# Window attention with exponentials one quarter later and a patch convolution on 32-row tiles

## The edit

In attention, ScalarE takes the exponential of the quarter before instead of the current one, the query product and its copy move from the second to the third quarter, and VectorE's division goes behind the subtraction. The steps of the text layer are placed at other points of the quarters, with the waits that this needs. In the opening, the pixels lie on 128 partitions in four groups of 32, the convolution's weights are repeated four times, and the 16 products become four rounds of four products on tiles of 32 rows.

```diff
--- before.py
+++ after.py
@@ -598,15 +598,19 @@
                                           start=(half == 0), stop=(half == 1))
                     m.then_inc(pv_mm, 2)
 
-                def text_read(k, j):
+                def text_read(k, s):
                     base = layer_base(k)
-                    if base is not None:
-                        pe.wait_ge(text.step, CREDIT + base + (text.EXP if j else text.LOG))
-                    elif last_norm(k):
-                        if j:
-                            pe.wait_ge(text.final, CREDIT + 2)
-                        else:
-                            pe.wait_ge(text.step, CREDIT + TL * text.STEPS + text.LOG)
+                    if base is None and not last_norm(k):
+                        return
+                    b = TL * text.STEPS if base is None else base
+                    if s == 2:
+                        pe.wait_ge(text.step, CREDIT + b + text.CENTRE)
+                    if s == 3:
+                        pe.wait_ge(text.step, CREDIT + b + text.LOG)
+                    if s == 6 and base is not None:
+                        pe.wait_ge(text.step, CREDIT + b + text.EXP)
+                    if s == 7 and base is None:
+                        pe.wait_ge(text.final, CREDIT + 2)
 
                 def projection(c, q_row):
                     pe.wait_ge(o_out, CREDIT + 2 * (BC + c + 1))
@@ -625,14 +629,15 @@
                         return
                     b = TL * text.STEPS if base is None else base
                     if s == 1:
-                        pe.wait_ge(q_out, CREDIT + BC + c + 2)
+                        pe.wait_ge(k_out, CREDIT + BC + c + 2)
                         pe.wait_ge(text.step, CREDIT + b + text.ADD)
                         pe.matmul(gp[:, 0:TT], core.ones128[:, :], text.x[:, :], start=True, stop=True).then_inc(text.step, 1)
                     if s == 2:
+                        pe.wait_ge(q_out, CREDIT + BC + c + 2)
                         pe.wait_ge(text.step, CREDIT + b + text.SQUARE)
                         pe.matmul(gp[:, 0:TT], core.ones128[:, :], text.sq[:, :], start=True, stop=True).then_inc(text.step, 1)
                     if s == 5 and base is not None:
-                        pe.wait_ge(q_out, CREDIT + BC + c + 2)
+                        pe.wait_ge(k_out, CREDIT + BC + c + 2)
                         pe.wait_ge(text.weights, 16 * (6 * blk + k))
                         pe.wait_ge(text.step, CREDIT + b + text.AFFINE)
                         pe.matmul(gp[:, 0:TT], text.w[:, 0:TD], text.h[:, :], start=True, stop=True)
@@ -663,22 +668,26 @@
                         transposes(cb, qb)
                     if q == 0 and not is_first(c):
                         v_products(j, c, 1, None)
-                    if q == 1 and ahead:
+                    if q == 2 and ahead:
+                        text_read(k, 4 * j + 2)
                         q_product(1 - j, c + 1)
                     if q == 3 and not is_first(c):
-                        text_read(k, j)
+                        text_read(k, 4 * j + 3)
                         projection(c - 1, c + 1 if ahead else None)
                     if q < 3:
                         score(j, c, q + 1)
                     elif ahead:
                         score(1 - j, c + 1, 0)
+                    if q == 1:
+                        text_steps(k, 4 * j + 1, c)
                     if behind:
                         values(jb, cb, qb)
                     if q == 3 and ahead:
                         v_products(1 - j, c + 1, 0, None if is_first(c) else c - 1)
                     if q == 0 and ahead:
                         k_product(1 - j, c + 1)
-                    text_steps(k, 4 * j + q, c)
+                    if q == 2:
+                        text_steps(k, 4 * j + 2, c)
 
                 def finish():
                     for q in (2, 3):
@@ -750,12 +759,12 @@
                     if s == 3:
                         act.wait_ge(text.step, CREDIT + b + text.VAR)
                         act.activation(text.lg[:, :], gp[:, 0:TT], ACT.Ln, bias=core.eps[:, :]).then_inc(text.step, 1)
-                    if s == 6 and base is not None:
+                    if s == 5 and base is not None:
                         act.wait_ge(text.step, CREDIT + b + text.GATES)
                         act.activation(text.ex[:, 0:2 * TT], gp[:, 0:2 * TT], ACT.Exp, scale=-1.0)
                         act.activation(text.sq[:, :], gp[:, 0:TT], ACT.Relu)
                         act.activation(text.ex[:, 2 * TT:3 * TT], gp[:, TT:2 * TT], ACT.Exp).then_inc(text.step, 1)
-                    if s == 6 and base is None:
+                    if s == 5 and base is None:
                         act.wait_ge(text.final, CREDIT + 1)
                         act.activation(text.logits, gp[:, 0:2 * TXT].rearrange("p (b t) -> p b t", t=TXT),
                                        ACT.Copy).then_inc(text.final, 1)
@@ -771,7 +780,16 @@
                     if s == 4:
                         act.wait_ge(text.step, CREDIT + b + text.LOG)
                         act.activation(text.rs[:, :], text.lg[:, :], ACT.Exp, scale=-0.5).then_inc(text.step, 1)
-                    if s == 5:
+                    if s == 7 and base is not None:
+                        act.wait_ge(text.step, CREDIT + b + text.PLUS1)
+                        act.activation(text.ex[:, :], text.ex[:, :], ACT.Ln).then_inc(text.step, 1)
+
+                def text_affine(k, s):
+                    base = layer_base(k)
+                    if base is None and not last_norm(k):
+                        return
+                    b = TL * text.STEPS if base is None else base
+                    if s == 4:
                         gamma, beta = ((text.final_gb[:, 0:1], text.final_gb[:, 1:2]) if base is None else
                                        (text.w[:, 2 * TD:2 * TD + 1], text.w[:, 2 * TD + 1:2 * TD + 2]))
                         if base is not None:
@@ -779,9 +797,6 @@
                         act.wait_ge(text.step, CREDIT + b + text.SCALE)
                         act.activation(text.h[:, :], text.sc[:, :], ACT.Identity, scale=gamma,
                                        bias=beta).then_inc(text.step, 1)
-                    if s == 7 and base is not None:
-                        act.wait_ge(text.step, CREDIT + b + text.PLUS1)
-                        act.activation(text.ex[:, :], text.ex[:, :], ACT.Ln).then_inc(text.step, 1)
 
                 def text_gates(k, s):
                     base = layer_base(k)
@@ -800,32 +815,42 @@
                     vt_copy(0, 0, 0)
                     vt_copy(0, 0, 1)
 
+                def quarter_before(c, q):
+                    return (c - 1, 3) if q == 0 else (c, q - 1)
+
                 def slot(k, j, c, q):
                     cb, qb = two_before(c, q)
                     behind = not (is_first(c) and q < 2)
                     ahead = not is_last(c)
-                    text_from_bank(k, 4 * j + q)
+                    if q == 3:
+                        text_from_bank(k, 4 * j + 3)
                     if q % 2 == 0 and not is_first(c):
                         reciprocals(c - 1, q // 2)
                     if behind:
                         pt_copy(cb, qb, 0)
                         pt_copy(cb, qb, 1)
-                    text_steps(k, 4 * j + q)
                     if q == 0 and not is_first(c):
                         vt_copy(j, c, 1)
-                    if q == 1 and ahead:
+                    if q == 2 and ahead:
                         q_copies(1 - j, c + 1)
                     if q == 3 and not is_first(c):
                         proj_copy(1 - j, c - 1)
-                    exponential(c, q)
+                    text_steps(k, 4 * j + q)
+                    if not (is_first(c) and q == 0):
+                        exponential(*quarter_before(c, q))
                     if q == 0 and ahead:
                         k_copy(1 - j, c + 1)
+                    if q == 0:
+                        text_affine(k, 4 * j)
+                    if q == 1:
+                        text_from_bank(k, 4 * j + 1)
                     if q == 3 and ahead:
                         vt_copy(1 - j, c + 1, 0)
                     text_gates(k, 4 * j + q)
 
                 def finish():
                     reciprocals(NCH - 1, 0)
+                    exponential(NCH - 1, 3)
                     for q in (2, 3):
                         pt_copy(NCH - 1, q, 0)
                         pt_copy(NCH - 1, q, 1)
@@ -873,19 +898,19 @@
                     dve.tensor_tensor(text.xc[:, :], text.x[:, :], gp[:, 0:TT], ALU.subtract).then_inc(text.step, 1)
 
                 def text_scan(k, s):
-                    if s != 0 or layer_before(k) is None:
+                    if s != 1 or layer_before(k) is None:
                         return
                     dve.wait_ge(text.step, CREDIT + layer_before(k) + text.INPUT)
```

(43 more changed lines are left out.)

## The program it belongs to

```python
h = conv_general_dilated(x, pe_w, (4, 4), 'VALID') + pe_b             # opening
# _swin_block, twice, the second with shifted windows
h = _layernorm(x, n1g, n1b); xw = _window_partition(h)                # 7x7 windows, 8 heads of 8
q, k, v = split(xw @ qkv_w.T + qkv_b)
attn = einsum('bhnd,bhmd->bhnm', q * SCALE, k) + rpb[rpi] (+ mask)
attn = softmax(attn)
o = einsum('bhnm,bhmd->bhnd', attn, v) @ proj_w.T + proj_b
x = shortcut + _window_reverse(o)
x = x + gelu(_layernorm(x) @ w1.T + b1) @ w2.T + b2
# text, 12 layers
x = x + min_gru(layernorm(x, ln_g[i], ln_b[i]), W[i])
```

## The kernel as it stood

| what | value |
|---|---|
| median of three executions | 2084.3 us (2081.73 to 2085.55) |
| profiled execution, its own time | 2087.09 us |
| its span in the trace | 2085.3 us |
| busy: PE / DVE / ACT / POOL | 1688.7 / 1337.6 / 1370.2 / 1163.8 us |
| score products of the first attention begin / end | 98.8 / 354.3 us |
| score products of the second attention begin / end | 498.9 / 757.5 us |
| DVE bias, maximum, subtraction of one quarter (mean of one) | 974, 970, 975 ns |
| ACT exponential of one quarter; one of two copies of the transposes | 858 ns; 589 ns |

### One profiled run, no edit

One profiled execution on the slowest core, in us unless ns is written; L12 is line 12 of the kernel. 1 busy time (PEld: TensorE's weight loads), 2 busy tenths in 40 slices (PEclk: granted clock), 3 DMA queues, 4 the chain that ended last, 5 costly groups with the idle time before them and its releaser, 6 DMA issues. The chain is left out here.

```text
span 2085.3 us, 43433 instructions
## 1 busy us (share of the span) xinstructions
PE 1688.7 (81%) x15300; PEld 668.1 (32%) x15300; DVE 1337.6 (64%) x1920; ACT 1370.2 (66%) x2705; POOL 1163.8 (56%) x1334
## 2 busy tenths in 40 slices
PE   7598888796988878977777777787766595899999
PEld 3255555223555542322222222222211121233333
DVE  3377777324777753288999999999999515211121
ACT  5577777665777766686777667677665476555554
POOL 3656554316666633169999999999998604000000
PEclk9899999898999989977677667666675799999999
DMA  2000000000000000047566456556554000000000
GB/s 74 3 5 5 8 5 3 1 1 4 5 8 5 5 2 1 1 113 164 112 137 138 111 135 139 113 129 140 119 124 97 20 1 1 5 9 12 12 12 16
DMA packets 58441, 103.97 MB, mean 50 GB/s; under 512 B 18496, under 2 KB 36992, under 8 KB 58112
## 3 DMA queue, kind: packets, MB, share of 16 engines
q1 hardware_dynamic: 58240, 101.32, 21.5%
HBM read 84.26 MB, written 17.03 MB: 49 GB/s over the span
## 5 line engine op out<-in xcount | busy, mean ns | idle before, releaser
L1423 POOL TENSOR_TENSOR mb_hc<-mb_hst,mb_crep 128x396 f32<-128x396 f32 x512 | 516.0, 1026 | 41.8 <-DVE mb_hst L1379 35.7
L1379 DVE TENSOR_TENSOR_SCAN mb_hst<-mb_da,mb_carry,mb_dr 128x396 f32<-128x396 f32 x448 | 461.0, 1029 | 0.0
L1243 ACT ACTIVATE mb_da<-mb_rep,a_t 128x396 f32<-128x396 f32 x512 | 304.3, 619 | 152.5 <-DVE mb_hst L1379 143.7
L1365 DVE TENSOR_TENSOR mb_dr<-mb_rep,mb_brep 128x396 f32<-128x396 f32 x512 | 283.2, 553 | 7.3 <-issue 6.7
L1193 PE MATMUL mb_ysum<-mb_hc,pack_mamba 128*32 128x396 f32 x1024 | 161.9, 716 | 101.5 <-POOL mb_hc L1423 101.1
L1609 ACT ACTIVATE me_hid<-me_ps,pack_moe 128x396 f32<-128x396 f32 x256 | 137.3, 587 | 141.1 <-PE me_ps L1557 141.1
L463 POOL TENSOR_TENSOR at_km<-at_kf,pack_base 128x784 f32<-128x784 f32 x128 | 192.7, 1515 | 57.6 <-ACT at_kf L699 56.6
L1181 PE MATMUL mb_brep<-mb_bc,pack_mamba 32*128 32x396 f32 x256 | 159.7, 713 | 27.7 <-DVE mb_dr L1365 26.8
L723 ACT ACTIVATE at_e<-at_e 128x784 f32<-128x784 f32 x128 | 109.8, 858 | 89.6 <-DVE at_e L857 89.6
L845 DVE TENSOR_TENSOR at_scores<-at_scores,bias 128x784 f32<-128x784 f32 x128 | 124.6, 974 | 42.7 <-PE at_scores L558 42.5
L729 ACT ACTIVATE at_pt<-at_tp 98x512 f32<-98x512 f32 x256 | 137.4, 589 | 11.2 <-PE at_tp L570 11.1
(11 more groups left out here) (196 smaller groups left out, 3130.2 us busy)
## 6 DMA issues: line engine op xcount, KB each, us to landing
mb_rep<-dt_rows SPq DMA_DIRECT2D x128, 396.0 KB, 6.7
mb_crep<-c_rows SPq DMA_DIRECT2D x128, 198.0 KB, 8.5
dt_rows<-mb_dtu SPq DMA_DIRECT2D x32, 396.0 KB, 2.4
out_dram<-me_tok SPq DMA_DIRECT2D x32, 99.0 KB
tx_w<-txt_w_dram SPq DMA_DIRECT2D x12, 129.0 KB, 2.0
pack_swin<-swin_dram SPq DMA_DIRECT2D x2, 649.5 KB, 7.7
pack_mamba<-mamba_dram SPq DMA_DIRECT2D x1, 1040.5 KB, 10.2
pack_moe<-moe_dram SPq DMA_DIRECT2D x1, 977.0 KB, 4.8
```

The source lines that it names most:

```text
L1243: act.activation(da[:, g % DAB, :], rep[:, k % 2, w % 4, 0, :], ACT.Exp, scale=p["A"][:, w:w + 1]).then_inc(decay, 1)
L1365: dve.tensor_tensor(dr[g % DRB][:, :CH], rep[:, k % 2, w % 4, 1, :], brep[g4 % 2][:, :CH], ALU.mult).then_inc(driven, 1)
L1379: dve.tensor_tensor_scan(hst[:, g % HSB, :], da[:, g % DAB, :], dr[g % DRB][:, :CH], before, ALU.mult, ALU.add).then_inc(scanned, 1)
L1423: pool.tensor_tensor(hc[:, g % HCB, :], hst[:, g % HSB, :], crep[:, k % 2, w // 4, :], ALU.mult).then_inc(hc_done, 1)
```

## On the chip

Faster: a run takes 2.6% less time than it did.

The changed kernel takes 2029.11 us (median of four, 2027.31 to 2029.98) where the kernel before, on the same chip, takes 2083.71 us: 54.6 us less, ratio 0.9737 with a 95% interval of 0.972 to 0.9754. The profiled execution took 2027.31 us, with a span of 2025.5 us. So totals go by medians here, and the split by the traces.

The account below looks back on a forecast made before the run. The prediction took attention to be bound by TensorE together with a loop of waits through the engines' orders. From 2084 us it took off 30 us for both attentions and 10 us for the opening: 2044 us, range 2022 to 2066 us.

Parts of the forecast that it names:

- VectorE's wait for the reciprocal and ScalarE's for the subtraction: In the second attention, waits of 43.6 and 33.8 us in 220 us, which the change should make nearly vanish.
- TensorE's wait for the copies of the transposes: In attention, the values products' wait for the copy, 13.2 us in 220 us of the second, was expected to stay.
- its idle eighth: In both attentions TensorE idles about 5 of every 40 us, at most about 60 us; roughly half, 30 us, returns.
- loops broken entirely: In attention, the case that the loops of waits between the engines break entirely: time near 2024 us.
- the strongest other way: In attention, later division holds even quarters' values products and transposes wait for an exponential: 2138 or about 2095 us; slower 0.07.
- the other half of this danger: In attention, the transposes wait for an exponential ending just before them; part of 0.5 us lost per quarter, 64 us.
- 10 us for the opening: In the opening's convolution, with four tiles at once, 16 copies of 0.59 us bound it: 9 to 11 us sooner.

## Looking back

### Why the time fell by 54.6 us, and where the prediction was right or wrong

**The main cause.** Most of the gain lies in the two attentions, 39.3 us by the traces, and the largest part of that is the query product's move from the second to the third quarter. With that product put back alone the kernel took 2055.96 us instead of 2029.11, 27 us more. In the old order of exponential and division the same move is worth 21.6 us (2064.47 to 2042.86 us). The third quarter begins with the reciprocals ahead of the copies of the transposes, and the query product's 0.9 us fills TensorE's wait for them: that wait fell from 7.8 to 1.5 us in 200 us of the first attention with this move alone in the old order, and in the new order the waits of the values product for copies and division fell from 10.5 to 2.1 us. The second quarter has no reciprocals and needs no filling. There the query product held up the scores of the third quarter: in one row of the timelines they started 1.87 us after the transposes (221.22 and 223.09), and without the product 0.58 us after them (215.90 and 216.48). How the gain divides between the third quarter and the second wasn't measured apart. Nor were the text steps' old places tried with the rest of the changed kernel left as it is, so what they are worth beside the moved query product isn't known.

**The whole sum.** Each step, by the first to last start of the score products of both attentions together: 514.1 us before; 506.2 us with only the text steps moved; 484.4 us with the query product moved as well; 477.2 us with the late exponential on top, or 473.9 us with the late division instead; 474.8 us with both. That is 7.9, 21.8 and 7.2 or 10.5 us, and nothing that can be told from noise for the second of the two. The size of a step depends on the order in which the moves are taken: the text steps' places are worth 7.9 us here and 50 us where exponential and division are late (below), the query product's move 21.8 and 23.0 us. The opening adds 12.05 us by the trace; alone it took the kernel from 2083.75 to 2068.41 us.

That is 51.4 of the 59.8 us by which the two spans differ. The other 8.4 us are 3.1 us between the two attentions (144.6 against 141.5 us) and 5.4 us behind the second (1327.8 against 1322.4 us). Apart from the last quarter of each attention the change touches neither, and in the kernels of the experiments these two stretches take 139.4 to 144.7 and 1320.5 to 1328.0 us. So the 8.4 us are most likely the executions', of which the one before was 3.4 us above its median.

TensorE's waits add up to the same. From 110 to 310 us it waited 10.7 us for the copies of the transposes and 10.8 us for the shared bank before, of 21.8 us idle. In the changed kernel it waits 1.9 us for the copies, 5.2 us for the shared bank and 0.2 us for the division, of 8.1 us idle.

**The prediction said that VectorE's wait for the reciprocal and ScalarE's for the subtraction would nearly vanish.** Right for ScalarE (no such row is left) and mostly for VectorE (42.9 to 11.5 us in 220 us of the first attention, 43.6 to 18.7 us in the second). But these large waits were worth less than their length. With only the exponential late, ScalarE's wait was gone and the kernel 16.5 us faster. With the new places of query product and text, putting both moves back brought the waits back, 42.0 and 27.6 us in 200, and cost 13.8 us. Either move alone is enough: without the late division the kernel took 2031.96 us, without the late exponential 2028.81 us. They cut the same loop, division to subtraction to exponential to the next copies, at two places. Where this loop is whole it reaches TensorE through the shared bank and not through the copies: with both moves back and the query product in the third quarter, TensorE waited 1.5 us for the copies (1.9 in the changed kernel), but 3.6 us in 200 before the query product and the projection for text steps, rows that the changed kernel doesn't have. In the old places the late exponential alone took away the projection's wait for the text's logarithm (3.7 us) and left the one for the copies (10.7 and 10.6 us).

**The prediction said that TensorE's wait for the copies of the transposes would stay, since copy, values product and next transposes remain a chain, and so only half of its idle eighth would come back: 30 us.** This step was wrong, and with it the term was mis-sized: 39.3 us came. The chain remains, but a wait also depends on what TensorE has to do between the transposes and the values product. The query product was put just there, and the wait fell from 11.7 to 2.6 us in 220 us of the first attention and from 13.2 to 4.8 us in the second. The prediction listed the move in no term of its sum. TensorE's idle time went from 21.8 to 8.1 us in 110 to 310 us (busy 178.20 and 191.86 of 200), which is 63% and not half. The predicted 2044 us and its range of 2022 to 2066 us hold the 2029.11 us all the same, because the range allowed for nearly all of the idle time; the move that brought most of it back wasn't what the prediction counted on. The time near 2024 us that it gives for loops broken entirely takes off the 60 us of the attentions and leaves out its own 10 us of the opening; with them it is 2014 us.

**The prediction named as the strongest other way that the later division holds up the values product of the even quarters.** That danger is real: with the late division alone the kernel took 2117.74 us, 34 us more, with waits of up to 2.3 us, after one of which the granted clock fell from 1.00 to 0.55. With the late exponential added it was still 2119.14 us. The long waits came only in the third quarter of every second row, and not in every even quarter. In the changed kernel the wait is 1.2 us in 220 us, and the transposes' wait for the exponential, the other half of this danger, 0.5 us. Two things take it away. The text steps' new places are worth 50 us over both attentions where exponential and division are late (548.2 to 497.8 us), though only 7.9 us where they are not. Two of the old places show in the trace of the kernel with only the late division, once in each text layer, which takes two rows. In the third quarter VectorE's text step stood ahead of the bias and waited 1.0 us for a product of TensorE, so bias, maximum, subtraction and the division behind them came late, and the values product waited 2.2 to 2.3 us. In the first quarter the text's scan stood ahead of the next bias; it waited 0.61 us for GpSimd and lasted 1.72 us, where in the kernel before it takes 0.41 to 0.62 us. Now both stand behind the bias. How the 50 us divide between them and the other text steps wasn't tried. The query product in the third quarter covers the rest.

**The prediction took 10 us for the opening, bound by ScalarE's sixteen copies.** Nearly right: ScalarE's copies fill 2.02 of every 2.41 us. It came to 12.05 us. From the first product to the end of the last copy the block takes 11.0 instead of 21.9 us, 10.9 us less, and the first product starts 1.1 us sooner (5.09 instead of 6.20 us), since its pixels are there sooner. That the copies take 9.3 us from first to last, near the 9.4 us of the prediction, has luck in it: one takes 0.50 us in a round and not 0.59, but a round of products takes 1.69 us and not the 0.89 us of four score products, and since the next round waits for its banks, ScalarE waits 0.39 us in three rounds. The Trainium skill, page "TensorEngine Tiling (Array Packing)", section "PSUM Bottleneck", says that after a fourfold speedup of TensorE the copy out of PSUM may become the bottleneck. The trace agrees: four products in 1.69 us, their four copies in 2.02 us.

### What to carry to other kernels

When an engine works in a fixed order, look for each of its short waits at what it could do in between, and move independent work to the place where the longest dependency has to be bridged; here a product of 0.9 us moved by one quarter was worth 22 to 27 us, more than the 14 us of the two moves that together removed most of 70 us of other engines' waits in each 200 us. Moves in one order must be judged together: the late division loses 34 us alone, wins 14 us once the wait that it causes is covered (2042.86 to 2028.81 us), and nothing where another move already cuts the same loop. Price a wait by what it holds up on the engine that is nearly full, not by its own length.

### What the runs showed of the hardware

A stall of TensorE can cost more than itself. After a wait of 2.29 us for the division, which ended at 252.64 us, the granted clock was 0.55 from 252 to 258 us, nearly the 1.2 GHz level, and a score product took 1.59 us instead of 0.89. In the kernels whose waits of TensorE were 1.2 us at most, the clock stayed at 1.00 from 110 to 310 us. The whole stretch of 110 to 310 us had a granted clock of 0.92 in the kernel with only the late division. All 13 of its waits of 2.20 to 2.29 us were followed by a clock of 0.50 to 0.72, taken over the 6 us from the wait's end. With the late exponential added, 11 of 13 were; after the waits that ended at 558.07 and 592.40 us the clock stayed at 1.00. So such a wait mostly costs the clock, but not each time.

VectorE's scan of 128x128 took 0.41 us where nothing of GpSimd's ran beside it, and 0.99 us (changed kernel) or 1.72 us (only the late division) where it began beside GpSimd's product of 1.51 us for the keys. In these it ended 0.2 to 0.3 us after GpSimd's product (244.97 and 244.68 us, 181.59 and 181.30 us). VectorE's subtraction beside the same product kept its 0.97 us.

Four products on tiles of 32 rows, with all 128 columns each, ran in 1.69 us together. Before, sixteen one behind another took 21.24 us, 1.33 us each, so a round of four is 3.1 times as fast.
